# A vision-transformer layer on one core: the one-hot matrix is rounded behind two parts of h, and small weights' lower parts are made behind all of h

## The chip, the core and the metric

The kernel runs on one core of one Trainium2 chip. The metric is the device time of one execution in microseconds (us), as a median over runs. The profile is of one execution, taken by the hardware profiler; its times count from its first instruction.

## The reference

Sixteen images of 96 x 96 become 37 tokens each (36 patches and a class token) of 192 features, so 592 tokens. One transformer layer follows: attention with 12 heads of 16 and a causal mask, a sum with h and a layer norm, then a mixture of 8 experts of which each token takes 2, and again a sum and a layer norm. All is float32.

```python
tok = einsum('bnd,de->bne', patches, W_emb) + b_emb
h = concatenate([cls, tok], axis=1) + pos_embedding
q, k, v = (einsum('bnd,hdk->bhnk', h, W) + b for W, b in ((Wq, bq), (Wk, bk), (Wv, bv)))
weights = softmax(where(causal, q @ k.T, -inf) * scale)
h = layernorm(h + (weights @ v) @ Wo + bo)
logits = h @ Wr + br                      # top 2 of 8 experts, softmax over the two
out = layernorm(h + sum of the two experts' outputs, by their shares)
```

## The kernel before

Features lie on the partitions and tokens along the free dimension. To keep float32 accuracy on TensorE, most operands are held as two parts: an upper part, rounded by ACT to the float32r format (a `Copy` into a tile of that type), and a lower part, the difference, which DVE or POOL makes by a subtraction. A product is then a sum of matmuls over upper and lower parts.

Each engine runs its own list of instructions in the order of the source, and waits on semaphores where it needs another's work. The stages around the change are these.

- **Embedding** (up to about 15 us). PE multiplies six chunks of 128 patch values with `W_emb`, into four banks: two halves of the tokens (296 each) for features 0 to 127 and the same halves for features 128 to 191. SP's DMAs bring, in this order, `W_emb` and x, `wqk_raw`, `sm` (all small constants in one tile), `wv_raw`, `sel_raw` and then the expert weights into a ring of four.
- **h.** For part n of four (n = 0, 1: features 0 to 127, halves 0 and 1; n = 2, 3: features 128 to 191), DVE's `embedded(n)` waits for the bank (`emb_done`), adds positions and bias (L695), and for n = 2, 3 adds the second half of the bank (L703). It posts `res_done`. ACT rounds that part (L536, `h_ahi` or rows 0 to 63 of `h_bst`, posts `h_hi_done`). DVE's `rests(n)` (L712) waits for it and makes the lower part (`h_alo`, or rows 64 to 127 of `h_bst`, posts `h_lo_done`). DVE's order is embedded(0), embedded(1), rests(0), embedded(2), rests(1), embedded(3), rests(2), rests(3).
- **Small weights.** On DVE ahead of `embedded(0)`: positions and biases (L679, L680), `key_bias` (L681), the router weights' lower part in `wr_sb` (L685), `bd_lo` (L687) and `wv_lo` (L689). On ACT ahead of the first L536: the roundings of the same weights, and then `sel_sb` (L530), the one-hot matrix that later spreads the routing shares over the experts' rows; ACT waits for its DMA (`sel_in`).
- **Queries and keys.** PE waits for two parts of h (`h_hi_done` 2) and runs L1060: 16 matmuls on `h_ahi`, 8 on `h_alo`, and after `h_hi_done` 4 and `h_lo_done` 4 the others, 60 in all. ACT adds biases to the queries (L562) and makes two of the keys' twelve head blocks (L556, with `key_bias`); DVE clears part of `values` (memset, L720) and then makes the other ten (L728).
- **Values.** POOL waits for all parts of h and copies each of `h_ahi`, `h_alo`, `h_bst` three times over (L405, `rep_ahi`, `rep_alo`, `rep_bst`). PE's `pair_values(0)` (L1113) needs the three copies and `wv_lo`.
- **Attention.** PE runs `pair_values(0)`, then `scores(0)` (L1092 and L1097; it waits for all queries and all keys), and goes on through eight pairs of images. The experts' stage follows, with `sel_sb` used by the `spreads` behind attention; PE waits for `sel_done` once, after the last projection.

POOL, before the copies, makes the query and key weights' lower parts (L399, `wqk_lo`).

Of the kernel before, what the change touches and what calls it, by code (L numbers as in the profile page):

```python
# [21 lines left out]
F32 = mybir.dt.float32  # L22
# [3 lines left out]
ALU = mybir.AluOpType  # L26
ACT = mybir.ActivationFunctionType
# [11 lines left out]
QG = 3  # L39
# [15 lines left out]
KEYS_ON_ACT = 2  # L55
# [16 lines left out]
COL = {}  # L72
# [7 lines left out]
def part_range(part):  # L80

    a, b = PARTS[part]
    return a * P, min(b * P, TOKENS) - a * P


def build_program(nc, x_t, w_emb, small, w_qk, w_v, w_o, sel, w_experts, out):
    with ExitStack() as ctx:
        def sb(stack, name, shape, dt=F32):
            return stack.enter_context(nc.sbuf_tensor(name, shape, dt))

        def sem(name):
            return ctx.enter_context(nc.semaphore(name))


        sm = sb(ctx, "sm", [P, SMALL])
# [5 lines left out]
        wr_sb = sb(ctx, "wr_sb", [P, 2, 2, EXPERTS], F32R)  # L101
        bd_hi = sb(ctx, "bd_hi", [P, D], F32R)
        bd_lo = sb(ctx, "bd_lo", [P, D], F32R)
# [21 lines left out]
        sel_sb = sb(ctx, "sel_sb", [P, FT * P], F32R)  # L125
# [6 lines left out]
        with ExitStack() as early:  # L132
# [6 lines left out]
            sel_raw = sb(early, "sel_raw", [P, FT * P])  # L139
            wqk_raw = sb(early, "wqk_raw", [P, 2, 2, D])  # L140
            wv_raw = sb(early, "wv_raw", [P, 2, D])
# [5 lines left out]
        with ExitStack() as att:  # L147
# [4 lines left out]
            wv_hi = sb(att, "wv_hi", [P, 2, D], F32R)  # L152
            wv_lo = sb(att, "wv_lo", [P, 2, D], F32R)
            with ExitStack() as proj:
# [6 lines left out]
                key_bias = sb(proj, "key_bias", [P, KEYS_ON_ACT])  # L161
# [29 lines left out]
        we_first_in, we_in, small_in, wqk_in, wv_in, wo_in, sel_in = (  # L191
            sem(n) for n in ("we_first_in", "we_in", "small_in", "wqk_in", "wv_in", "wo_in", "sel_in"))
# [8 lines left out]
        const_done, const_hi_done, const_lo_done, key_bias_done, bu1_done = (  # L201
            sem(n) for n in ("const_done", "const_hi_done", "const_lo_done", "key_bias_done", "bu1_done"))
# [20 lines left out]
        wv_hi_done, wv_lo_done, sel_done = sem("wv_hi_done"), sem("wv_lo_done"), sem("sel_done")  # L223
# [11 lines left out]
        def col(name, rows=P):  # L235
            a, b = COL[name]
            return sm[0:rows, a:b]
# [11 lines left out]
        def router_weights():  # L249
            return sm[:, COL["wr_a"][0]:COL["wr_b"][1]].rearrange("d (r e) -> d r e", r=2)  # L250
# [63 lines left out]
        def slots(t, half):  # L314

            return t.rearrange("d (m p k) -> d p m k", m=MEMBERS, p=PAIRS)[:, 4 * half:4 * half + 4]
# [5 lines left out]
        def by_pair(t):  # L322
            return t.rearrange("d (p m k) -> d p m k", p=PAIRS // 2, m=MEMBERS)
# [148 lines left out]
        def _(act):  # L472
# [53 lines left out]
            act.activation(wv_hi[:], wv_raw[:], ACT.Copy).then_inc(wv_hi_done, 1)  # L526
            act.activation(ident_bf[:], col("ident"), ACT.Copy).then_inc(const_done, 1)
            act.activation(causal_bf[:], col("causal"), ACT.Copy).then_inc(const_done, 1)
            act.wait_ge(sel_in, 16)
            act.activation(sel_sb[:], sel_raw[:], ACT.Copy).then_inc(sel_done, 1)  # L530

            for n in range(4):
                half, res, dst = n % 2, (res_a[:], res_b[0:DB, :])[n // 2], (h_ahi[:], h_bst[0:DB, :])[n // 2]
                cols = slice(half * HALF, (half + 1) * HALF)
                act.wait_ge(res_done, n + 1)
                act.activation(slots(dst, half), by_pair(res[:, cols]), ACT.Copy).then_inc(h_hi_done, 1)  # L536

            def split_hi_piece(k):

                lot, cols = k // 2, slice(k % 2 * PIECE, (k % 2 + 1) * PIECE)  # L540
                act.wait_ge(stage_in[k], 16)
                act.activation(experts_hi[:, lot, cols], stage[:, k % STAGES, :], ACT.Copy).then_inc(split_hi, 1)  # L542
# [72 lines left out]
            for u in range(LAST_STEP):  # L615
                if u < UNITS:
                    part, t = units[u]
                    n = part_range(part)[1]
# [7 lines left out]
                for v in due(u, SPREAD):  # L626
                    if v >= FT:
                        continue
                    n = part_range(units[v][0])[1]
# [27 lines left out]
        def _(dve):  # L657
# [19 lines left out]
            for part, rows in (("a", P), ("b", DB)):  # L677
                pos, bias, cls = (col(f"{n}_{part}", rows) for n in ("pos", "bemb", "cls"))
                dve.tensor_scalar(pos[:, 1:SEQ], pos[:, 1:SEQ], bias, None, ALU.add).then_inc(prep_done, 1)  # L679
                dve.tensor_scalar(pos[:, 0:1], pos[:, 0:1], cls, None, ALU.add).then_inc(prep_done, 1)  # L680
            dve.tensor_scalar(key_bias[:], col("head_mask")[:, 0:KEYS_ON_ACT],  # L681
                              sm[:, COL["bk"][0] + QG - 1:COL["bk"][0] + QG], None, ALU.mult)\
                .then_inc(key_bias_done, 1)
            dve.wait_ge(const_hi_done, 2)
            dve.tensor_tensor(wr_sb[:, :, 1], router_weights(), wr_sb[:, :, 0].bitcast(F32), ALU.subtract)\  # L685
                .then_inc(const_lo_done, 1)
            dve.tensor_tensor(bd_lo[:], col("bd"), bd_hi[:].bitcast(F32), ALU.subtract).then_inc(const_lo_done, 1)  # L687
            dve.wait_ge(wv_hi_done, 1)
            dve.tensor_tensor(wv_lo[:], wv_raw[:], wv_hi[:].bitcast(F32), ALU.subtract).then_inc(wv_lo_done, 1)  # L689
            dve.wait_ge(prep_done, POSITIONS)  # L690

            def embedded(n):
                half, res, rows, part = n % 2, (res_a[:], res_b[0:DB, :])[n // 2], (P, DB)[n // 2], "ab"[n // 2]
                dve.wait_ge(emb_done, n + 1)
                dve.tensor_tensor(  # L695
                    res[:, half * HALF:(half + 1) * HALF].rearrange("d (b k) -> d b k", k=SEQ),
                    bank[n][0:rows, 0:HALF].rearrange("d (b k) -> d b k", k=SEQ),
                    col(f"pos_{part}", rows).unsqueeze(1).broadcast_to([rows, IMAGES // 2, SEQ]),
                    ALU.add).then_inc(res_done if n < 2 else res_b_part, 1)
                if n >= 2:  # L700

                    dve.wait_ge(res_b_part, n - 1)
                    dve.tensor_tensor(res[:, half * HALF:(half + 1) * HALF],  # L703
                                      res[:, half * HALF:(half + 1) * HALF], bank[n][DB:P, 0:HALF], ALU.add)\
                        .then_inc(res_done, 1)

            def rests(n):
                half, res = n % 2, (res_a[:], res_b[0:DB, :])[n // 2]
                hi, lo = ((h_ahi[:], h_alo[:]), (h_bst[0:DB, :], h_bst[DB:P, :]))[n // 2]
                dve.wait_ge(res_done, n + 1)  # L710
                dve.wait_ge(h_hi_done, n + 1)
                dve.tensor_tensor(slots(lo, half), by_pair(res[:, half * HALF:(half + 1) * HALF]),  # L712
                                  slots(hi.bitcast(F32), half), ALU.subtract).then_inc(h_lo_done, 1)

            for n in range(5):
                if n < 4:
                    embedded(n)
                if n >= 1:
                    rests(n - 1)
            dve.memset(values[:, :, :, :, VH * HD:VW], 0.0).then_inc(zero_fill, 1)  # L720
            for g in range(QG):
                dve.wait_ge(qk_ps, 2 * g + 1)
# [684 lines left out]
```

## Time and profile before

| | us |
|---|---|
| median of 3 runs | 126.74 |
| lowest, highest | 126.54, 127.45 |
| the profiled execution, its own time | 126.09 |
| its span, first to last instruction | 124.3 |
| PE busy, by the page (matmuls overlap) | 112.2 (90%) |
| DVE busy | 97.3 (78%) |
| POOL busy | 86.7 (70%) |
| ACT busy | 70.0 (56%) |

The table by stage gives the busy time of each engine in a stretch, the number of instructions in brackets, and TensorE's granted clock as a share of full speed. A row of a timeline is: start, length, engine, line, operation, what is written from what, count; in square brackets the idle time of the engine ahead of it and what ended it, where it was idle. Rows of the chain of waits have start, length, engine, tile and line.

### The profile page before, as it was taken

The page shows a single profiled execution, that of the slowest core. Times are in us where ns is not written, and L with a number is a line of the kernel's source. Part 1 is how long each engine was busy: PE and PEld are TensorE (multiplying, and loading weights), DVE is VectorE, ACT ScalarE, POOL GpSimd, SP SyncE. Part 2 cuts the span into 40 slices and gives each one's busy share as a digit, 9 for nine tenths or more (in the row PEclk, how much of TensorE's full clock was granted, in tenths as well). Part 3 has the DMA queues.
Part 4 walks back from the last instruction along what each step waited for, and adds up shares of the span by engine and source line. Part 5 has one row for each costly group of instructions (what it writes and reads, how often), then busy time and mean ns, then how long its engine had stood idle before and what let it go on. Part 6 is the DMA issues. An engine that isn't in the chain of part 4 may idle for free.

```text
span 124.3 us, 2709 instructions
## 1 busy us (share of the span) xinstructions
PE 112.2 (90%) x943; PEld 105.3 (85%) x943; DVE 97.3 (78%) x244; ACT 70.0 (56%) x158; POOL 86.7 (70%) x93
## 2 busy tenths in 40 slices
PE   6979879999999998999998999979999699999830
PEld 2569779989999987899988999969999699999730
DVE  6559888979977487779979957996699869669661
ACT  4396637836766636886665654547453333872540
POOL 8796945992999858856315967547799997857300
PEclk9999999999999999999999999999999999999996
DMA  3999950017065542200000000000456300000102
GB/s 76 361 394 419 399 191 0 0 20 214 1 143 162 162 120 31 91 0 5 0 0 3 5 3 0 0 0 10 125 178 234 126 0 8 0 3 0 63 0 83
DMA packets 6061, 11.28 MB, mean 91 GB/s; under 512 B 712, under 2 KB 3232, under 8 KB 6048
## 3 DMA queue, kind: packets, MB, share of 16 engines
q1 hardware_dynamic: 6048, 11.12, 27.3%
q8 instruction: 7, 0.11, 0.4%
q14 instruction: 6, 0.05, 0.1%
HBM read 10.65 MB, written 0.47 MB: 89 GB/s over the span
## 4 chain that ended last, share of the span: by engine, by line
PE 48%; DVE 15%; DMA 9%; issue 8%; POOL 6%; SPq 5%; ACT 5%; DVEq 1%; POOLq 0%
PE bank L1198 10%; PE bank L1244 7%; PE bank L1060 7%; PE bank L1113 6%; DMA sel_raw<-sel 6%; PE bank L1097 5%; POOL hid_lo L460 3%; PE bank L1138 3%; POOL glu L451 3%; DMA spread<-route_dram 2%; SPq L332 2%; PE bank L1124 2%; DVE gate L894 2%; DVE up L900 2%; DVE hid L912 2%
## 5 line engine op out<-in xcount | busy, mean ns | idle before, releaser
L451 POOL TENSOR_TENSOR glu<-silu,spread 128x256 f32<-128x256 f32 (+1 forms) x24 | 22.1, 924 | 14.5 <-ACT spread L633 7.1
L417 POOL TENSOR_TENSOR experts_lo<-stage,experts_hi 128x704 fp32r<-128x704 f32 x12 | 20.2, 1686 | 2.6 <-ACT experts_hi L542 1.6
L460 POOL TENSOR_TENSOR hid_lo<-hid,hid_hi 128x256 fp32r<-128x256 f32 (+1 forms) x22 | 18.9, 865 | 1.7 <-ACT hid_hi L613 1.7
L613 ACT ACTIVATE hid_hi<-hid 128x256 fp32r<-128x256 f32 (+1 forms) x24 | 10.8, 451 | 15.8 <-DVE hid L912 15.8
L622 ACT ACTIVATE silu<-gate 128x256 f32<-128x256 f32 (+1 forms) x24 | 10.8, 449 | 12.1 <-DVE gate L894 12.1
L912 DVE SCALAR_TENSOR_TENSOR hid<-up,glu 128x256 f32<-128x256 f32 (+1 forms) x24 | 16.4, 690 | 1.3 <-POOL glu L451 1.2
L894 DVE TENSOR_SCALAR gate<-bank,sm 128x256 f32<-128x256 f32 (+1 forms) x24 | 12.5, 520 | 5.9 <-PE bank L1198 5.8
L1244 PE MATMUL bank<-experts_hi,hid_hi 128*128 128x192 f32 (+1 forms) x60 | 16.3, 271 | 0.6 <-DVE hid_lo L921 0.6
L1244 PE MATMUL bank<-experts_hi,hid_lo 128*128 128x192 f32 (+1 forms) x60 | 16.2, 270 | 0.0
L1244 PE MATMUL bank<-experts_lo,hid_hi 128*128 128x192 f32 (+1 forms) x60 | 16.2, 269 | 0.0
L1198 PE MATMUL bank<-h_ahi,experts_hi 128*128 128x256 f32 (+1 forms) x48 | 14.9, 310 | 0.0
L1198 PE MATMUL bank<-h_bst,experts_lo 128*128 128x256 f32 (+1 forms) x48 | 14.3, 298 | 0.0
L1198 PE MATMUL bank<-h_ahi,experts_lo 128*128 128x256 f32 (+1 forms) x48 | 14.3, 298 | 0.0
L1198 PE MATMUL bank<-h_bst,experts_hi 128*128 128x256 f32 (+1 forms) x48 | 14.3, 297 | 0.0
L1198 PE MATMUL bank<-h_alo,experts_hi 128*128 128x256 f32 (+1 forms) x48 | 14.3, 297 | 0.0
L900 DVE TENSOR_SCALAR up<-bank,bu 128x256 f32<-128x256 f32 (+1 forms) x24 | 12.5, 519 | 1.7 <-PE bank L1198 1.2
L1244 PEld LDWEIGHTS bank<-experts_hi,hid_hi 128*128 128x128 f32 (+1 forms) x60 | 11.0, 183 | 1.0 <-DVE hid_lo L921 1.0
L429 POOL TENSOR_TENSOR probs<-expd,prob_inv 74x444 f32<-74x444 f32 x8 | 7.4, 929 | 5.4 <-DVE prob_inv L769 2.8
L1244 PEld LDWEIGHTS bank<-experts_lo,hid_hi 128*128 128x128 f32 (+1 forms) x60 | 11.0, 183 | 0.0
L1244 PEld LDWEIGHTS bank<-experts_hi,hid_lo 128*128 128x128 f32 (+1 forms) x60 | 10.9, 182 | 0.0
L572 ACT ACTIVATE expd<-shifted 74x444 f32<-74x444 f32 x8 | 4.6, 574 | 10.2 <-DVE shifted L762 10.2
L542 ACT ACTIVATE experts_hi<-stage 128x704 fp32r<-128x704 f32 x12 | 9.3, 780 | 0.0
(168 smaller groups left out, 333.1 us busy)
## 6 DMA issues: line engine op xcount, KB each, us to landing
stage<-w_experts SPq DMA_DIRECT2D x12, 352.0 KB, 3.1
x_raw<-x_t SPq DMA_DIRECT2D x6, 296.0 KB, 5.3
spread<-route_dram SPq DMA_DIRECT2D x8, 168.0 KB, 3.8
sel_raw<-sel SPq DMA_DIRECT2D x1, 768.0 KB, 7.7
spread<-route_dram SPq DMA_DIRECT2D x8, 84.0 KB, 3.7
we_raw<-w_emb SPq DMA_DIRECT2D x1, 480.0 KB, 4.0
wqk_raw<-w_qk SPq DMA_DIRECT2D x1, 384.0 KB, 6.5
out<-result SPq DMA_DIRECT2D x2, 192.0 KB, 2.0
```

The source lines that it names most:

```text
L417: pool.tensor_tensor(experts_lo[:, lot, cols], stage[:, k % STAGES, :], experts_hi[:, lot, cols].bitcast(F32), ALU.subtract).then_inc(spli ...
L451: pool.tensor_tensor(glu[:, r, 0:n], silu[:, r, 0:n], spread[:, spread_slot(u), 0:n], ALU.mult)\
L460: pool.tensor_tensor(hid_lo[:, r, 0:n], hid[:, r, 0:n], hid_hi[:, r, 0:n].bitcast(F32), ALU.subtract).then_inc(hid_lo_done, 1)
L542: act.activation(experts_hi[:, lot, cols], stage[:, k % STAGES, :], ACT.Copy).then_inc(split_hi, 1)
L613: act.activation(hid_hi[:, r, 0:n], hid[:, r, 0:n], ACT.Copy).then_inc(hid_hi_done, 1)
L622: act.activation(silu[:, u % RING, 0:n], gate[:, u % GU_RING, 0:n], ACT.Silu, scale=ALPHA)\
L894: dve.tensor_scalar(gate[:, r, 0:n], bank[GATE_BANK[u % 2]][:, 0:n], sm[:, COL["bg"][0] + t:COL["bg"][0] + t + 1], LIMIT, ALU.add, ALU.min)\
L900: dve.tensor_scalar(up[:, r, 0:n], bank[UP_BANK[u % 2]][:, 0:n], bu1[:, t:t + 1], LIMIT + 1.0, ALU.add, ALU.min).then_inc(up_done, 1)
L912: dve.scalar_tensor_tensor(out=hid[:, r, 0:n], in0=up[:, u % GU_RING, 0:n], scalar=1.0 - LIMIT, in1=glu[:, r, 0:n], op0=ALU.max, op1=ALU.m ...
L1060: mm = pe.matmul(bank[QK_BANK[n]][:, 0:HALF], wt[:, w, r, g, wc], h[:, hc], start=(h is h_ahi and m == 0 and wt is wqk_hi), stop=(h is h_b ...
L1198: mm = pe.matmul(ps, wt[:, lot, w], h[:, t0:t0 + n], start=(k == 0), stop=(k == 4))
L1244: mm = pe.matmul(acc(i), h[:, u % RING, cols], wt[:, t // TL, down_weights(t)], start=False, stop=(t == FT - 1 and k == 2), skip_group_che ...
```

## The change

On ACT, the wait for `sel_in` and the rounding of `sel_sb` go from in front of the first rounding of h to behind the second (n = 1). On DVE, the wait for the positions, `embedded`, `rests` and their loop go in front of `key_bias`, the router weights' lower part, `bd_lo` and `wv_lo`; these four now stand behind `rests(3)`, in front of the memset of `values`. No instruction is added or taken away. The removed copy of the two functions is the same text as the added one and is cut here.

```diff
--- before.py
+++ after.py
@@ -526,14 +526,15 @@
             act.activation(wv_hi[:], wv_raw[:], ACT.Copy).then_inc(wv_hi_done, 1)
             act.activation(ident_bf[:], col("ident"), ACT.Copy).then_inc(const_done, 1)
             act.activation(causal_bf[:], col("causal"), ACT.Copy).then_inc(const_done, 1)
-            act.wait_ge(sel_in, 16)
-            act.activation(sel_sb[:], sel_raw[:], ACT.Copy).then_inc(sel_done, 1)
 
             for n in range(4):
                 half, res, dst = n % 2, (res_a[:], res_b[0:DB, :])[n // 2], (h_ahi[:], h_bst[0:DB, :])[n // 2]
                 cols = slice(half * HALF, (half + 1) * HALF)
                 act.wait_ge(res_done, n + 1)
                 act.activation(slots(dst, half), by_pair(res[:, cols]), ACT.Copy).then_inc(h_hi_done, 1)
+                if n == 1:
+                    act.wait_ge(sel_in, 16)
+                    act.activation(sel_sb[:], sel_raw[:], ACT.Copy).then_inc(sel_done, 1)
 
             def split_hi_piece(k):
 
@@ -678,6 +679,36 @@
                 pos, bias, cls = (col(f"{n}_{part}", rows) for n in ("pos", "bemb", "cls"))
                 dve.tensor_scalar(pos[:, 1:SEQ], pos[:, 1:SEQ], bias, None, ALU.add).then_inc(prep_done, 1)
                 dve.tensor_scalar(pos[:, 0:1], pos[:, 0:1], cls, None, ALU.add).then_inc(prep_done, 1)
+            dve.wait_ge(prep_done, POSITIONS)
+
+            def embedded(n):
+                half, res, rows, part = n % 2, (res_a[:], res_b[0:DB, :])[n // 2], (P, DB)[n // 2], "ab"[n // 2]
+                dve.wait_ge(emb_done, n + 1)
+                dve.tensor_tensor(
+                    res[:, half * HALF:(half + 1) * HALF].rearrange("d (b k) -> d b k", k=SEQ),
+                    bank[n][0:rows, 0:HALF].rearrange("d (b k) -> d b k", k=SEQ),
+                    col(f"pos_{part}", rows).unsqueeze(1).broadcast_to([rows, IMAGES // 2, SEQ]),
+                    ALU.add).then_inc(res_done if n < 2 else res_b_part, 1)
+                if n >= 2:
+
+                    dve.wait_ge(res_b_part, n - 1)
+                    dve.tensor_tensor(res[:, half * HALF:(half + 1) * HALF],
+                                      res[:, half * HALF:(half + 1) * HALF], bank[n][DB:P, 0:HALF], ALU.add)\
+                        .then_inc(res_done, 1)
+
+            def rests(n):
+                half, res = n % 2, (res_a[:], res_b[0:DB, :])[n // 2]
+                hi, lo = ((h_ahi[:], h_alo[:]), (h_bst[0:DB, :], h_bst[DB:P, :]))[n // 2]
+                dve.wait_ge(res_done, n + 1)
+                dve.wait_ge(h_hi_done, n + 1)
+                dve.tensor_tensor(slots(lo, half), by_pair(res[:, half * HALF:(half + 1) * HALF]),
+                                  slots(hi.bitcast(F32), half), ALU.subtract).then_inc(h_lo_done, 1)
+
+            for n in range(5):
+                if n < 4:
+                    embedded(n)
+                if n >= 1:
+                    rests(n - 1)
             dve.tensor_scalar(key_bias[:], col("head_mask")[:, 0:KEYS_ON_ACT],
                               sm[:, COL["bk"][0] + QG - 1:COL["bk"][0] + QG], None, ALU.mult)\
                 .then_inc(key_bias_done, 1)
@@ -687,36 +718,6 @@
             dve.tensor_tensor(bd_lo[:], col("bd"), bd_hi[:].bitcast(F32), ALU.subtract).then_inc(const_lo_done, 1)
             dve.wait_ge(wv_hi_done, 1)
             dve.tensor_tensor(wv_lo[:], wv_raw[:], wv_hi[:].bitcast(F32), ALU.subtract).then_inc(wv_lo_done, 1)
-            dve.wait_ge(prep_done, POSITIONS)
-
...
-            for n in range(5):
-                if n < 4:
-                    embedded(n)
-                if n >= 1:
-                    rests(n - 1)
             dve.memset(values[:, :, :, :, VH * HD:VW], 0.0).then_inc(zero_fill, 1)
             for g in range(QG):
                 dve.wait_ge(qk_ps, 2 * g + 1)
```

## Rows read from the trace of the kernel before

**Rows 1.** Table by stage: PE, PEld, DVE, ACT, POOL busy, clock, DMA share, GB/s.

```profile
15.00:16.40 1.40, 0.00 (x0) 0.03 (x1) 0.38 (x1) 1.26 (x3) 1.24 (x3) 1.00 1.04 399
16.40:26.20 9.80, 9.78 (x70) 9.23 (x70) 9.09 (x19) 6.41 (x12) 6.81 (x6) 1.00 0.07 26
26.20:58.00 31.80, 31.05 (x343) 29.13 (x343) 24.92 (x66) 19.67 (x46) 24.38 (x19) 1.00 0.34 93
```

**Rows 2.** Chain of work that ended last, 5 to 32 us: start, length, what.

```profile
6.36 7.71 DMA sel_raw<-sel
...
16.41 3.50 PE bank L1060 x24
19.92 5.13 PE bank L1060 x36
```

**Rows 3.** Timeline of ACT, rounding of the one-hot matrix and of h.

```profile
14.09 1.49 ACT L530 ACTIVATE sel_sb<-sel_raw 128x1536 fp32r<-128x1536 f32 x1 [1.04 <-DMA sel_raw<-sel]
15.48 0.78 ACT L536 ACTIVATE h_ahi<-res_a 128x296 fp32r<-128x296 f32 x2
17.39 0.46 ACT L536 ACTIVATE h_bst<-res_b 64x296 fp32r<-64x296 f32 x1 [1.13 <-DVE res_b L703]
```

**Rows 4.** Timeline of DVE, the four constants and the first part of h.

```profile
13.19 0.21 DVE L681 TENSOR_SCALAR key_bias<-sm 128x2 f32<-128x2 f32 x1
13.32 0.16 DVE L685 TENSOR_TENSOR wr_sb<-sm,wr_sb 128x16 fp32r<-128x16 f32 x1
13.40 0.34 DVE L687 TENSOR_TENSOR bd_lo<-sm,bd_hi 128x192 fp32r<-128x192 f32 x1
13.67 0.54 DVE L689 TENSOR_TENSOR wv_lo<-wv_raw,wv_hi 128x384 fp32r<-128x384 f32 x1
14.14 0.45 DVE L695 TENSOR_TENSOR res_a<-bank,sm 128x296 f32<-128x296 f32 x1
```

**Rows 5.** Timeline of DVE, lower parts of h, then memset and keys.

```profile
16.02 0.47 DVE L712 TENSOR_TENSOR h_alo<-res_a,h_ahi 128x296 fp32r<-128x296 f32 x1 [1.06 <-ACT h_ahi L536]
...
18.75 0.47 DVE L712 TENSOR_TENSOR h_bst<-res_b,h_bst 64x296 fp32r<-64x296 f32 x1
...
19.32 0.46 DVE L712 TENSOR_TENSOR h_bst<-res_b,h_bst 64x296 fp32r<-64x296 f32 x1
...
20.05 0.91 DVE L720 MEMSET values<- 111x1024 f32 x1 [0.28 <-issue]
21.00 5.03 DVE L728 TENSOR_SCALAR keys<-bank,sm 128x296 f32<-128x296 f32 x10
```

**Rows 6.** Timeline of POOL, first and last of the three copies of h.

```profile
19.93 1.69 POOL L405 TENSOR_SCALAR rep_ahi<-h_ahi 128x1776 fp32r<-128x1776 f32 x1 [2.99 <-DVE h_bst L712]
...
23.24 1.70 POOL L405 TENSOR_SCALAR rep_bst<-h_bst 128x1776 fp32r<-128x1776 f32 x1
```

**Rows 7.** Timeline of all engines ahead of the first scores (PEld: weight loads).

```profile
24.99 0.17 PEld L1113 LDWEIGHTS bank<-wv_hi,rep_ahi 128*111 128x111 f32 x1 [0.17 <-POOL rep_bst L405]
...
25.09 1.04 ACT L562 ACTIVATE queries<-bank,sm 64x296 f32<-64x296 f32 x2 [0.26 <-PE bank L1060]
...
26.20 0.11 PEld L1092 LDWEIGHTS bank<-causal_bf,ident_bf 74*74 74x74 bf16 x1 [0.17 <-issue]
```

**Rows 8.** Timeline of PE, last embedding matmul of the first bank.

```profile
13.71 0.30 PE L1025 MATMUL bank<-x_lo,we_sb 128*128 128x296 f32 x1
```

**Rows 9.** Timelines of POOL and DVE where both subtract; line L673: duration ns min/median/max.

```profile
13.20 1.48 POOL L399 TENSOR_TENSOR wqk_lo<-wqk_raw,wqk_hi 128x192 fp32r<-128x192 f32 x1
...
15.08 0.59 POOL L399 TENSOR_TENSOR wqk_lo<-wqk_raw,wqk_hi 128x192 fp32r<-128x192 f32 x1
...
7.96 1.27 POOL L383 TENSOR_TENSOR we_sb<-we_raw,we_sb 128x256 fp32r<-128x256 f32 x1
...
8.56 1.31 DVE L673 TENSOR_TENSOR x_lo<-x_raw,x_hi 128x592 fp32r<-128x592 f32 x1
...
L673 DVE TENSOR_TENSOR x_lo<-x_raw,x_hi x6: 760/902/1310, 4.9 to 11.4; 128x592 fp32r<-128x592 f32 x6
```

More of the change, by code:

```diff
@@ L680, in _ @@
                 dve.tensor_scalar(pos[:, 0:1], pos[:, 0:1], cls, None, ALU.add).then_inc(prep_done, 1)
[L681 to L689, printed above, removed]
             dve.wait_ge(prep_done, POSITIONS)
@@ L719, in _ @@
                     rests(n - 1)
+            dve.tensor_scalar(key_bias[:], col("head_mask")[:, 0:KEYS_ON_ACT],
+                              sm[:, COL["bk"][0] + QG - 1:COL["bk"][0] + QG], None, ALU.mult)\
+                .then_inc(key_bias_done, 1)
+            dve.wait_ge(const_hi_done, 2)
+            dve.tensor_tensor(wr_sb[:, :, 1], router_weights(), wr_sb[:, :, 0].bitcast(F32), ALU.subtract)\
+                .then_inc(const_lo_done, 1)
+            dve.tensor_tensor(bd_lo[:], col("bd"), bd_hi[:].bitcast(F32), ALU.subtract).then_inc(const_lo_done, 1)
+            dve.wait_ge(wv_hi_done, 1)
+            dve.tensor_tensor(wv_lo[:], wv_raw[:], wv_hi[:].bitcast(F32), ALU.subtract).then_inc(wv_lo_done, 1)
             dve.memset(values[:, :, :, :, VH * HD:VW], 0.0).then_inc(zero_fill, 1)
```

## Prediction

> **What bounds the kernel now.** I read the page first for the whole span, then the table by stage, the chain of work that ended last, and the timelines of ACT, DVE, POOL and PE around the stretch that the change touches (12 to 27 us). The table by stage [rows 1] shows one hole in TensorE's work: from 15.0 to 16.4 us it runs no matmul, at a granted clock of 1.00. Behind it TensorE is busy 9.78 of 9.80 us, and from 26.2 to 58 us 31.05 of 31.80. So a delay ahead of the first `scores` reaches the end nearly whole, and so does a gain there.
>
> The chain [rows 2] explains the hole: `sel_raw` lands at 14.07, ACT rounds it (1.49 us), then rounds both halves of the first 128 rows of h, and the query/key matmuls L1060 start at 16.41. ACT's timeline [rows 3] shows why h waited: `embedded(0)` had ended at about 14.6 on DVE [rows 4], but its rounding started at 15.48, behind `sel_sb`. The reader should therefore see about 0.9 us to be had at this point. The question is which engine is next.
>
> For that I look at what released the first `scores` (L1092) at 26.20. Three things came to an end just ahead of it: the last queries on ACT at 26.13, ten `keys` instructions on DVE at 21.00 + 5.03 = 26.03, and `pair_values(0)`, whose weight loads began at 24.99, released by POOL's `rep_bst` [rows 5, 6, 7]. Query/key matmuls, queries and copies all move earlier with h. DVE's keys do not: they run without a gap, and start when DVE has finished h, then a memset.
>
> **The change part by part.**
>
> *ACT.* `sel_sb` goes behind the second rounding of h. `embedded(0)` needs the first bank of the embedding, whose last matmul ends at 13.71 + 0.30 = 14.01 [rows 8]; before, DVE reached it at 14.14 behind the constants. So it starts at about 14.06, 0.08 earlier, and ends at 14.51; the second ends at 14.91. ACT's first rounding starts at 14.54, not 15.48; the second waits for its sum, starts at 14.94 and with some 0.43 ends at 15.37, where the pair ended at 15.48 + 0.78 = 16.26 [rows 3]. PE followed 0.15 after that (16.41), so L1060 starts at about 15.5: 0.9 us earlier.
>
> The wait for `sel_in` now stands at 15.37, and the data landed at 14.07, so it costs nothing. Queued behind it are ACT's roundings of the last 64 rows. `sel_sb` takes 1.49, to about 16.8, where the third sum is ready at 16.45 (17.39 before, less the 0.94 worked out below): ACT is some 0.3 late there. That is hidden: DVE's `rests(2)` has two further instructions in front of it and comes only at 18.75 - 0.94 = 17.81 [rows 5], against a rounded part ready at 16.8 + 0.46 = 17.26. Without that cover it would cost 0.3. `sel_sb` itself is wanted only behind all of attention. No DMA moves and no queue of SP or POOL is passed.
>
> *DVE up to the last rest.* `rests(0)` came at 16.02, 0.54 behind the start of ACT's first rounding [rows 3, 5]; it now comes at 15.08, 0.94 earlier. All that follows to the last `rests(3)` has the same instructions and lengths. Its end moves from 19.32 + 0.46 = 19.78 to 18.84.
>
> *DVE behind it.* The four constants (`key_bias`, `wr`'s, `bd_lo`, `wv_lo`) are moved from in front of `embedded(0)` to here. They took from 13.19 to 13.67 + 0.54 = 14.21, so 1.02 us [rows 4]. In the old place they stood largely in a wait for PE (until 14.01), so moving them gains the 0.08 above. In the new place they lie on DVE's way to the keys. Their end is 18.84 + 1.02 = 19.86, about where `rests(3)` ended before (19.78). Their readers have time: `key_bias` is read by ACT with the last key group, the router's weights behind attention, `wv_lo` by `pair_values(0)` at 24 us or later.
>
> Then the memset of 0.91 and the keys. Before, 0.28 us without a named releaser lay between `rests(3)` and the memset [rows 5]. If that is the memset's own, it comes again: memset at 20.14, keys at 21.08, their end at 26.11, 0.08 later than before. If it is gone, the end is 25.83. If in addition the first constant pays such a gap, 26.39. I take 26.11, since the gap stood right in front of the memset.
>
> *POOL and PE.* `rep_ahi` started 0.15 behind the last rest (19.93), so now at about 19.00, amid the constants. The nearest row for that meeting is an earlier `wqk_lo` at 13.20: it took 1.48 us against 0.59 for the same shape at 15.08, 0.89 more, and ended at 14.68, just behind `wv_lo`'s 14.21 plus the greater part of its own length [rows 9]. DVE's constants had their usual lengths. By that row POOL is kept out until `wv_lo` ends at 19.86 and its three copies (1.69 to 1.70 each) end between 24.0 (no delay) and 24.9 (all of it lost). PE has its 60 L1060 matmuls, which ended at 19.92 + 5.13 = 25.05 [rows 2], done at about 24.1, and `pair_values(0)` loads its last weights 1.0 us behind the copies, by 26.0 at the latest. That lies beside the keys. If POOL were another 0.2 later, it would set the start.
>
> *Sum.* The first `scores` followed ACT's queries by 0.07 (26.13 to 26.20). Queries now end near 25.2, so the keys release it: 26.11 + 0.07 = 26.18, with 25.90 and 26.46 as the ends. Against 26.20 that is -0.02 us (-0.30 to +0.26). Of the 0.9 us that h gains, nothing is left: the constants take it back on DVE, and PE's hole moves from 15 us to the stretch ahead of the first `scores`. The profiled execution took 126.09 (span 124.3 and 1.8 around it); the median of the runs shown is 126.74, so 0.65 more. The sum gives 126.1 for the execution and **126.7** for the median.
>
> *Where the trace has two answers.* With other neighbours POOL got in between two DVE instructions: the `x_lo` at 8.56 took 1.31 against 0.76 at the least, since the POOL subtraction from 7.96, itself held up by the `x_lo` before, went first and ended at 9.23 [rows 9]. So a pending POOL instruction may pass the next DVE one, and it did not at 13.20. The Trainium skill (SBUF — State Buffer, section "Who interferes with whom") states that a VectorE instruction with two SBUF inputs and a GpSimd instruction that reads SBUF exclude each other for the whole instruction, and that the order of issue decides who is blocked. By that rule `rep_ahi`, issued ahead of `wv_lo`, would go first, which is the first rival below; the row at 8.56 agrees, the one at 13.20 does not.
>
> **The rivals.**
>
> 1. *Slower: `wv_lo` waits for a whole copy of POOL.* `bd_lo` is issued at about 18.84 + 0.21 = 19.05 and ends at 19.39; POOL asks from 19.00 on; `wv_lo` is issued at about 19.3. If POOL goes in at that point, as at 8.56, `rep_ahi` ends between 19.00 + 1.69 = 20.69 and 0.3 later, and `wv_lo` about 0.5 behind, at 21.2 to 21.5 instead of 19.86. Memset, keys and `scores` are 1.35 to 1.65 late: 128.05 to 128.35, I say 128.2. It decides when POOL's request wins against the DVE instruction in line. If `bd_lo` loses too, another copy of 1.7: 129.9; with the `wr` part as well 131.6. For it: 8.56. Against it: in 13.20 to 14.21 the very same four instructions kept POOL out.
>
> 2. *The whole gain.* Were the keys not on the path, `scores` would start when `pair_values(0)` allows, with copies 0.9 earlier at about 25.3: 0.9 less, 125.8. For it: the hole of [rows 1] does shrink by 0.9. Against it: keys take 5.03 without a gap, and would have to start at 20.1, when the constants are barely done and the memset still ahead.
>
> 3. *The change doesn't do what it says:* ACT's late `sel_sb` delays the last 64 rows of h. It needs 0.55 us of cover gone (17.26 against 17.81). Price up to 0.3: 127.0; it stays in the forecast's own range.
>
> **How the numbers follow.** Forecast with its bounds (third rival included) 0.60: own range 126.4 to 127.0. First rival with one copy 0.25, with two or three 0.08. Whole gain, or most of it, 0.07. The predicted time is the forecast's, 126.7. Forecast and one copy together make 0.85, so the range is 126.3 to 128.4. A measurement of this kernel tells about 1% from no change: 125.5 and 128.0. Faster by over 1% asks for more than the whole 0.9: 0.02. Slower by over 1%: the two- and three-copy cases and two thirds of the one-copy case, whose price stands just over the line: 0.25. Within 1%: 0.73.
>
> **What would show it.** Right: `h_ahi` at about 14.55 and L1060 at 15.5; `sel_sb` from 15.3; `rests(3)` ending near 18.84; constants of usual length behind it, `rep_ahi` lengthened by up to 0.9; keys starting between 20.8 and 21.4 and the first `scores` near 26.2, released by DVE with PE idle in front. Wrong: a `bd_lo` or `wv_lo` of 1.5 us or more with an unlengthened `rep_ahi` (first rival); keys starting at 20.1 (second); `rests(2)` waiting for ACT (third). The prediction also falls if the shift at 26.2 does not last to the end, which [rows 1] speak against.

## The result, and the profile after

The changed kernel takes 131.8 us in the median (130.65 to 133.54, 10 runs), the kernel before in the same session 126.66. The ratio is 1.0389, with a 95% interval of 1.0345 to 1.0433: slower by 3.9%. The profiled execution took 132.23 us (span 130.4), against 126.09 (124.3). Some executions, of the kernel before too by their time and mean clock, have one more spell at half clock (51 to 55 us in e1's profile), worth some 1.7 us between e1's times of 125.4 to 125.7 and of 127.1 to 127.2.

The order of the instructions is as described, and h is early, as intended. ACT's timeline of the changed kernel:

```profile
14.96 0.82 ACT L534 ACTIVATE h_ahi<-res_a 128x296 fp32r<-128x296 f32 x2 [1.81 <-DVE res_a L687]
15.69 1.48 ACT L537 ACTIVATE sel_sb<-sel_raw 128x1536 fp32r<-128x1536 f32 x1
17.07 0.43 ACT L534 ACTIVATE h_bst<-res_b 64x296 fp32r<-64x296 f32 x1
```

The roundings start at 14.96 instead of 15.48 [rows 3], in an execution in which the embedding itself was 0.34 later (its first bank ended at 14.35, not 14.01 [rows 8]). `sel_sb` follows and delays nobody. Now DVE's timeline behind it, in the order of time:

```profile
18.81 0.46 DVE L704 TENSOR_TENSOR h_bst<-res_b,h_bst 64x296 fp32r<-64x296 f32 x1
19.31 0.23 DVE L712 TENSOR_SCALAR key_bias<-sm 128x2 f32<-128x2 f32 x1
19.44 0.17 DVE L716 TENSOR_TENSOR wr_sb<-sm,wr_sb 128x16 fp32r<-128x16 f32 x1
19.53 1.84 DVE L718 TENSOR_TENSOR bd_lo<-sm,bd_hi 128x192 fp32r<-128x192 f32 x1
21.29 2.04 DVE L720 TENSOR_TENSOR wv_lo<-wv_raw,wv_hi 128x384 fp32r<-128x384 f32 x1
23.49 0.91 DVE L721 MEMSET values<- 111x1024 f32 x1 [0.16 <-issue]
24.43 0.59 DVE L729 TENSOR_SCALAR keys<-bank,sm 128x296 f32<-128x296 f32 x1
```

`rests(3)` ends at 19.27, 0.5 before its old place [rows 5]. Then `bd_lo` takes 1.84 us and `wv_lo` 2.04, where they took 0.34 and 0.54 [rows 4]. POOL's timeline over the same stretch says why:

```profile
19.43 1.72 POOL L405 TENSOR_SCALAR rep_ahi<-h_ahi 128x1776 fp32r<-128x1776 f32 x1 [2.99 <-DVE h_bst L704]
21.12 1.79 POOL L405 TENSOR_SCALAR rep_alo<-h_alo 128x1776 fp32r<-128x1776 f32 x1
22.89 1.99 POOL L405 TENSOR_SCALAR rep_bst<-h_bst 128x1776 fp32r<-128x1776 f32 x1
```

The two take turns. `rep_ahi` goes first and ends at 21.15; `bd_lo`, which started 0.1 us behind it, ends at 21.37, 0.2 behind the copy's end. Then `rep_alo` goes, to 22.91, and `wv_lo` ends at 23.33. Each of the two waited for a copy to end and paid 1.5 us for it. The copies themselves lost 0.03, 0.1 and 0.3 against 1.69 [rows 6]. The keys start at 24.43, not 21.00. PE's timeline ahead of the first scores:

```profile
25.89 0.26 PE L1114 MATMUL bank<-wv_lo,rep_bst 128*111 128x192 f32 x1
29.61 0.56 PE L1093 MATMUL bank<-causal_bf,ident_bf 74*74 74x444 bf16 x1 [3.46 <-DVE keys L729]
```

PE is through with `pair_values(0)` at 26.15, as before, and waits 3.46 us for DVE's keys. The first `scores` come 3.4 us late (26.23 before). The last 2.7 us of the loss are in the table by stage, with the columns of [rows 1]:

```profile
15.00:16.40 1.40, 0.78 (x6) 0.57 (x5) 1.15 (x4) 1.40 (x3) 1.32 (x3) 1.00 1.03 397
16.40:26.20 9.80, 9.37 (x69) 8.75 (x67) 9.37 (x15) 7.08 (x13) 6.81 (x6) 1.00 0.07 24
26.20:58.00 31.80, 27.67 (x282) 25.79 (x284) 23.26 (x55) 15.05 (x34) 20.35 (x17) 0.89 0.33 92
...
26.00:28.70 2.70, 0.15 (x2) 0.00 (x0) 2.70 (x7) 0.00 (x0) 2.27 (x2) 1.00 0.30 74
28.70:35.50 6.80, 5.89 (x26) 5.48 (x27) 4.39 (x10) 1.52 (x3) 0.03 (x1) 0.50 0.25 77
35.50:42.00 6.50, 6.50 (x71) 6.28 (x70) 5.31 (x12) 3.23 (x7) 5.50 (x5) 1.00 0.23 61
```

The hole from 15.0 to 16.4 is half filled, and a larger one has opened in front of 29.6. In it the granted clock falls to 0.50 (1.2 GHz) at 28.7 and comes back at 35.5. The last pair's `scores` come at 51.64, 22.0 us behind the first; before it was 19.3. So 3.4 us at the first scores and 2.7 at half clock make the 6.1 by which this profiled execution is longer; from there on nothing more is lost.

### The profile page after: what moved, and what is told of

It reads as the page before. It is cut to its first block, busy times and chain, and to the rows that moved or that the text cites. A ratio compares the mean times of both kernels' runs of the same rounds, so it can differ in the third digit from the quotient of the medians.

```text
span 130.4 us, 2709 instructions
## 1 busy us (share of the span) xinstructions
PE 114.5 (88%) x943; PEld 107.3 (82%) x943; DVE 100.7 (77%) x244; ACT 69.6 (53%) x158; POOL 87.0 (67%) x93
## 4 chain that ended last, share of the span: by engine, by line
PE 45%; DVE 24%; issue 7%; DMA 7%; POOL 7%; ACT 4%; SPq 2%; DVEq 1%; POOLq 0%
PE bank L1199 9%; PE bank L1245 7%; PE bank L1114 6%; PE bank L1098 6%; PE bank L1026 5%; DMA we_raw<-w_emb 4%; DVE keys L729 4%; POOL hid_lo L460 3%; DMA spread<-route_dram 3%; PE bank L1139 3%; POOL glu L451 2%; PE bank L1093 2%; PE bank L1125 2%; DVE gate L895 2%; DVE up L901 2%
## 5 line engine op out<-in xcount | busy, mean ns | idle before, releaser
L913 DVE SCALAR_TENSOR_TENSOR hid<-up,glu 128x256 f32<-128x256 f32 (+1 forms) x24 | 16.4, 691 | 1.3 <-POOL glu L451 1.2
L753 DVE TENSOR_REDUCE top_score<-bank 74x12 f32<-74x444 f32 x8 | 4.9, 617 | 7.2 <-PE bank L1098 7.2
```

Source lines behind the costliest of these rows:

```text
L913: dve.scalar_tensor_tensor(out=hid[:, r, 0:n], in0=up[:, u % GU_RING, 0:n], scalar=1.0 - LIMIT, in1=glu[:, r, 0:n], op0=ALU.max, op1=ALU.m ...
```

## The experiments

The theory (A below) was that POOL's copies of h and DVE's subtractions of two operands in SBUF exclude each other, and that this, and TensorE's clock after the wait, is the whole loss. The main rivals were that the late `sel_sb` delays the keys, that the constants are slow in their new place for another reason, and that the half clock does not come from the wait.

### Each half alone

```diff
 # e1_act_only: the kernel before, and on ACT
-            act.wait_ge(sel_in, 16)
-            act.activation(sel_sb[:], sel_raw[:], ACT.Copy).then_inc(sel_done, 1)
             for n in range(4):
...
+                if n == 1:
+                    act.wait_ge(sel_in, 16)
+                    act.activation(sel_sb[:], sel_raw[:], ACT.Copy).then_inc(sel_done, 1)
 # e2_dve_only: the changed kernel with exactly these lines as they were before
```

> The ACT half of the change alone: sel_sb is rounded behind the second part of h, the four constants stay in front of embedded(0). Theory A (POOL's copies hold up bd_lo and wv_lo only where these stand behind rests(3)): rests(3) ends 0.9 us earlier, memset and keys follow it at once, the first scores come at about 25.3 instead of 26.2, and the time is 125.8 us (ratio 0.993). Theory B (the late rounding of sel_sb is what delays the keys, through ACT): the last two parts of h come late, and the time is above 127.5 us.

> The DVE half alone: sel_sb stays in front of the first part of h, the constants go behind rests(3). Theory A: rests(3) ends near 19.8 as before, POOL's copies start 0.15 behind it amid the constants, bd_lo and wv_lo take about 1.8 and 2.0 us, the first scores come 10.3 us behind rests(3), at about 30.1, TensorE falls to half clock, and the time is about 133 us. Theory B: without the late sel_sb the constants cost at most their own 1.0 us: 127.7 us.

ACT's half alone gives 125.48 us against 126.1, a ratio of 0.9982 (0.9936 to 1.0027): not told from the kernel before. DVE's half alone gives 133.31, 1.0589 (1.0556 to 1.0622). So the ACT half is harmless, and the DVE half has all of the loss; theory B falls twice. The medians of e1 and of the kernel before differ by 0.6 us, as much as the first scores below, but the interval does not tell them apart. In e2 the first scores come at 30.07 (30.1 expected), 0.46 later than in the changed kernel; the rest of the 2.0% between the two ratios is not in these two traces. From the timelines of e1's DVE and PE:

```profile
15.09 0.81 DVE L713 TENSOR_TENSOR h_alo<-res_a,h_ahi 128x296 fp32r<-128x296 f32 x1 [0.22 <-ACT h_ahi L534]
...
19.46 0.91 DVE L721 MEMSET values<- 111x1024 f32 x1 [0.28 <-issue]
...
25.64 0.35 PE L1093 MATMUL bank<-causal_bf,ident_bf 74*74 74x444 bf16 x1
```

The first scores come at 25.64, 0.6 earlier than before, but not at the 25.3 that was expected: the first lower part of h took 0.81 us against 0.47 [rows 5], while POOL's third `wqk_lo` ran from 14.99 to 15.58. That is another meeting of the same kind, 0.34 us long. In e2, from DVE's timeline, the two constants are long again without the late `sel_sb`:

```profile
19.99 1.84 DVE L717 TENSOR_TENSOR bd_lo<-sm,bd_hi 128x192 fp32r<-128x192 f32 x1
21.75 2.03 DVE L719 TENSOR_TENSOR wv_lo<-wv_raw,wv_hi 128x384 fp32r<-128x384 f32 x1
```

### The meeting taken away, three ways

```diff
 # the changed kernel, and on POOL ahead of the three copies of h
+            pool.wait_ge(wv_lo_done, 1)       # e3_copies_wait
+            pool.wait_ge(const_lo_done, 2)    # e6_wait_bd
 # e7_one_input: the changed kernel, and on DVE
-            dve.tensor_tensor(bd_lo[:], col("bd"), bd_hi[:].bitcast(F32), ALU.subtract)
+            dve.tensor_tensor(bd_lo[:], bank[3][:, 0:D], bd_hi[:].bitcast(F32), ALU.subtract)
...
-            dve.tensor_tensor(wv_lo[:], wv_raw[:], wv_hi[:].bitcast(F32), ALU.subtract)
+            for r in range(2):
+                ins = dve.tensor_tensor(wv_lo[:, r], bank[3][:, 0:D], wv_hi[:, r].bitcast(F32), ALU.subtract)
+            ins.then_inc(wv_lo_done, 1)
```

> The whole change, but POOL's three copies of h also wait for wv_lo, so that no copy runs beside the constants. Theory A: bd_lo and wv_lo take their usual 0.34 and 0.54, the copies start about 1.2 us behind rests(3) and end near 25.1, the first scores come near 26.3, the clock stays at full speed, and the time is about 126.8 us. Rival C (the constants are long in their new place for another reason, such as where they stand behind rests(3)): bd_lo and wv_lo stay near 2 us and the time is 131 us or more.

> The whole change, with POOL's copies also waiting for bd_lo, so that rep_ahi is issued while wv_lo runs. Theory A: wv_lo keeps its 0.54 us, rep_ahi waits for it (about 0.3 to 0.5 us more than 1.69), the keys start as if there were no copies, at about 1.2 us behind wv_lo's end, the first scores near 26.3, and the time is that with the copies behind all constants or a little less: 126.4 to 127.0 us. Rival: wv_lo is held up all the same and the time is 129 us.

> The whole change, but bd_lo and wv_lo (in two halves) are made from one operand in SBUF and one in PSUM, of the same sizes; the values of these two weights, and so the output, are then other ones. Copies and constants overlap as in the changed kernel. Theory A (it is the second operand in SBUF that meets POOL's copies): each of the three instructions takes 0.35 us or so, the copies take 1.69, the first scores come near 26.4 and the clock stays at 1.00. Rival C (any DVE work beside the copies is slow there): they take 1.5 us or more each and the first scores come at 29 us or later.

With the copies behind the constants (e3), the time is 127.63 us where 126.8 was expected, a ratio of 1.0126 (1.0104 to 1.0148); the profiled execution took 126.41. From e3's timelines:

```profile
19.38 0.35 DVE L719 TENSOR_TENSOR bd_lo<-sm,bd_hi 128x192 fp32r<-128x192 f32 x1
19.65 0.55 DVE L721 TENSOR_TENSOR wv_lo<-wv_raw,wv_hi 128x384 fp32r<-128x384 f32 x1
...
20.39 1.69 POOL L406 TENSOR_SCALAR rep_ahi<-h_ahi 128x1776 fp32r<-128x1776 f32 x1 [4.87 <-DVE wv_lo L721]
...
26.48 0.36 PE L1094 MATMUL bank<-causal_bf,ident_bf 74*74 74x444 bf16 x1
```

The constants have their usual lengths in the new place: it is not the place. The first scores come at 26.48, near the 26.3 expected. e6, with `rep_ahi` issued while `wv_lo` runs, gives 1.0039 (1.0 to 1.0077), 127.09 us. From e6's timelines:

```profile
20.05 0.55 DVE L721 TENSOR_TENSOR wv_lo<-wv_raw,wv_hi 128x384 fp32r<-128x384 f32 x1
...
20.33 1.83 POOL L406 TENSOR_SCALAR rep_ahi<-h_ahi 128x1776 fp32r<-128x1776 f32 x1 [3.62 <-DVE bd_lo L719]
```

`wv_lo` keeps its length, and the copy is 0.14 longer. The first scores come at 26.89, not at the 26.3 expected, in an execution in which `rests(3)` ended at 19.53; in e3 it ended at 19.13, and in both the first scores follow some 7.35 us behind. These two are what the prediction's sum describes, a kernel in which POOL gives way.

e7 lets copies and constants overlap, but takes one operand from PSUM, so the two weights and the output get other values than the layer's:

```profile
18.99 1.73 POOL L405 TENSOR_SCALAR rep_ahi<-h_ahi 128x1776 fp32r<-128x1776 f32 x1 [3.00 <-DVE h_bst L704]
...
19.19 0.36 DVE L718 TENSOR_TENSOR bd_lo<-bank,bd_hi 128x192 fp32r<-128x192 f32 x1
19.47 0.61 DVE L721 TENSOR_TENSOR wv_lo<-bank,wv_hi 128x192 fp32r<-128x192 f32 x2
```

With a copy running beside them all the time, the subtractions take 0.36 and twice 0.35; the first scores come at 26.06, and the one time is 125.98 us. So in these two subtractions it is the second operand in SBUF that waits for the copy, not DVE work as such. The Trainium skill (SBUF — State Buffer, section "Who interferes with whom") says that a VectorE instruction with at most one SBUF input, outside the modes that use two ports, does not contend with GpSimd; this run agrees.

### TensorE kept busy in the wait

```diff
 # e4_pe_busy: the changed kernel, and on PE
             pair_values(0)
+            for _ in range(13):
+                pe.matmul(bank[3][:, :], zeros_bf[:, 0:P], zeros_bf[:], start=True, stop=True)
```

> The whole change, and 13 idle matmuls of 512 columns on PE between pair_values(0) and the first scores, into a bank that nobody reads then: they fill most of the wait of 3.5 us. Theory A with the clock: bd_lo and wv_lo are as long as in the changed kernel, the first scores come when they did there, but the granted clock stays at 1.00 behind them, and the time is about 2.7 us less, 129.1 us. Rival D (the half clock does not come from PE's wait, or costs nothing at the end): 131.8 us.

It takes 129.41 us, a ratio of 1.0245 (1.0198 to 1.0291), where the changed kernel had 1.0389. From e4's timeline of PE, and its table by stage from the first scores on:

```profile
25.69 2.98 PE L1252 MATMUL bank<-zeros_bf 128*128 128x512 bf16 x13
29.32 0.35 PE L1093 MATMUL bank<-causal_bf,ident_bf 74*74 74x444 bf16 x1 [0.64 <-DVE keys L729]
...
29.30:36.00 6.70, 6.68 (x59) 6.48 (x60) 5.72 (x13) 2.85 (x5) 2.21 (x2) 1.00 0.16 51
```

The first scores are as late as in the changed kernel (`bd_lo` and `wv_lo` took 1.84 and 2.04 again), but the clock stays at 1.00, and the eighth `scores` come 19.3 us behind the first, as before the change. So the half clock comes from the wait; it is worth 2.7 us in the trace and 1.4% (1.0389 less 1.0245), some 1.8 us, in the times. Rival D falls.

### Who goes first

Why had the constants kept POOL out at 13.20 [rows 9] and not here? Five kernels, each with one execution, shift who is issued when. The kernel before, once beside each, took 128.01 us (e9, e10) and 127.86 (e11, e12), so the readings rest on the timelines and not on the times. The diff leaves out the declarations of `scratch`, `spare` and `spare_done`.

```diff
 # the changed kernel, and on POOL ahead of the copies
+            pool.wait_ge(const_lo_done, 1)    # e5_wait_wr
+            pool.wait_ge(key_bias_done, 1)    # e9_wait_key
+            pool.tensor_tensor(scratch[:], h_ahi[:, 0:D].bitcast(F32), h_alo[:, 0:D].bitcast(F32),
+                               ALU.subtract).then_inc(pool_zero, 1)    # e10_pool_subtract
 # e12_key_later: the changed kernel, and on DVE ahead of key_bias
+            dve.tensor_scalar(spare[:], col("cls_a"), col("bemb_a"), None, ALU.add).then_inc(spare_done, 1)
 # e11_key_last: the kernel before, key_bias moved from in front of the other three constants to behind them
```

> The whole change, with POOL's copies also waiting for the router weights' lower part (the second of the four constants), so that rep_ahi is issued while bd_lo runs and before wv_lo is. Theory A (a waiting POOL copy passes the DVE instruction that is issued after it): bd_lo has its usual 0.34 us, wv_lo takes about 2.0 us behind rep_ahi, one copy's length is lost instead of two, the first scores come 1.5 us earlier than in the changed kernel. Rival E (a run of DVE instructions that has begun keeps POOL out to its end, as the kernel before did at 13.20): bd_lo and wv_lo both have their usual lengths, and rep_ahi is 0.5 to 0.8 us longer than 1.69.

> The whole change, with POOL's copies also waiting for key_bias, the first of the four constants. rep_ahi is then issued about 0.3 us later than in the changed kernel relative to the constants: while bd_lo runs, some 0.1 us before wv_lo is issued. Theory A (whichever side was issued first goes first at a handover): bd_lo 0.34 us, rep_ahi starts its work behind bd_lo, wv_lo waits for it and takes about 2.0 us, first scores near 27.8. Rival E (DVE instructions that stand in line keep POOL out): bd_lo and wv_lo have their usual lengths, rep_ahi takes 2.1 us or more, first scores near 26.4.

In e5 the copy was issued within 0.01 us of `wv_lo`, later than planned. From e5's timelines:

```profile
19.53 0.55 DVE L721 TENSOR_TENSOR wv_lo<-wv_raw,wv_hi 128x384 fp32r<-128x384 f32 x1
...
19.53 2.10 POOL L406 TENSOR_SCALAR rep_ahi<-h_ahi 128x1776 fp32r<-128x1776 f32 x1 [3.34 <-DVE wr_sb L717]
```

DVE went first, the copy lost 0.4, no time is lost at the keys, and the run took 126.29 us. That is the picture that rival E had forecast; with the two issued together it does not decide between E and issue order. (In the changed kernel the router weights' part, recorded 0.01 us behind `rep_ahi`, kept its length too, 0.17; in e12 below `key_bias`, 0.01 behind as well, did not.) In e9 the copy came 0.08 ahead of `wv_lo`. From e9's:

```profile
19.21 1.70 POOL L406 TENSOR_SCALAR rep_ahi<-h_ahi 128x1776 fp32r<-128x1776 f32 x1 [3.28 <-DVE key_bias L713]
...
19.29 2.03 DVE L721 TENSOR_TENSOR wv_lo<-wv_raw,wv_hi 128x384 fp32r<-128x384 f32 x1
```

and e9's timeline of PE and table by stage:

```profile
27.61 0.56 PE L1094 MATMUL bank<-causal_bf,ident_bf 74*74 74x444 bf16 x1 [1.81 <-DVE keys L730]
...
26.20:29.30 3.10, 1.69 (x7) 1.60 (x8) 1.72 (x4) 0.00 (x0) 1.73 (x2) 0.71 0.52 130
29.30:36.00 6.70, 6.70 (x55) 6.41 (x54) 5.91 (x13) 3.35 (x6) 2.74 (x3) 0.88 0.14 48
```

Now POOL went first, `wv_lo` paid 1.5 us, and the first scores came at 27.61 (27.8 expected): rival E falls. The run took 130.65, with a granted clock of 0.50 from 28 to 30 us and again from 55 to 58. Between the two lie 0.08 us of issue time and 1.25 us at the first scores. The Trainium skill (SBUF — State Buffer, section "Who interferes with whom") has it that the order of issue decides; e9 agrees.

> The whole change, with a POOL subtraction of 192 columns (the form of wqk_lo, into a tile of its own) in front of the copies, issued when rep_ahi was in the changed kernel, just before the router weights' part. Theory A (issue order): the subtraction goes first, bd_lo waits for it (about 0.9 us), wv_lo then waits for rep_ahi (2.0 us), and the copies alternate with the constants as before. Rival F (a POOL instruction with two inputs is kept out by the whole run of constants, as wqk_lo at 13.20 in the kernel before): bd_lo and wv_lo have their usual lengths, the subtraction takes 1.2 us or more, first scores near 26.4.

> The whole change, with one more DVE instruction of one column in front of key_bias, so that rep_ahi is issued within some 0.02 us of key_bias, as wqk_lo was at 13.20 in the kernel before, and 0.1 us before the next constant. Theory G: POOL's copy now waits for all four constants, rep_ahi is about 2.5 us long, bd_lo and wv_lo have their usual lengths, first scores near 26.5. Theory A alone: rep_ahi goes first, the router weights' part, bd_lo and wv_lo each wait for a copy, and the first scores come at 31 us or later.

In e10 a subtraction of POOL, issued at 18.97, went first too. From its timelines:

```profile
18.97 0.67 POOL L404 TENSOR_TENSOR scratch<-h_ahi,h_alo 128x192 fp32r<-128x192 f32 x1 [2.96 <-DVE h_bst L707]
...
19.08 0.77 DVE L721 TENSOR_TENSOR bd_lo<-sm,bd_hi 128x192 fp32r<-128x192 f32 x1
19.77 2.04 DVE L723 TENSOR_TENSOR wv_lo<-wv_raw,wv_hi 128x384 fp32r<-128x384 f32 x1
```

`bd_lo` waits for the subtraction and `wv_lo` for `rep_ahi`, as theory A had it (131.16 us); rival F, that a POOL instruction with two inputs gives way, falls. e12 puts `rep_ahi` and `key_bias` together; from its timelines:

```profile
18.94 1.69 POOL L406 TENSOR_SCALAR rep_ahi<-h_ahi 128x1776 fp32r<-128x1776 f32 x1 [2.99 <-DVE h_bst L705]
...
18.95 1.71 DVE L714 TENSOR_SCALAR key_bias<-sm 128x2 f32<-128x2 f32 x1
20.56 0.16 DVE L718 TENSOR_TENSOR wr_sb<-sm,wr_sb 128x16 fp32r<-128x16 f32 x1
20.65 1.84 DVE L720 TENSOR_TENSOR bd_lo<-sm,bd_hi 128x192 fp32r<-128x192 f32 x1
22.41 2.03 DVE L722 TENSOR_TENSOR wv_lo<-wv_raw,wv_hi 128x384 fp32r<-128x384 f32 x1
```

Three constants now pay a copy each. The first scores come at 30.73 and the run takes 133.2: theory G falls, and theory A was near (31 or later), though the third to pay is `key_bias`, of two columns and with one tensor as input, and not the router weights' part, which was issued between two copies. So a second tensor in SBUF, the reason in e7, is not the only one for which a DVE instruction waits for a copy.

> The kernel before, with key_bias moved from in front of the other three constants to behind them, all still ahead of embedded(0). POOL's second wqk_lo is then issued at about the time of the router weights' part and before bd_lo. Theory G (at 13.20 it was key_bias, issued 13 ns ahead, that put POOL behind the whole run of constants): now POOL's subtraction goes in, 0.6 to 0.7 us long, and bd_lo takes about 0.8 us. Rival H (the early place of the constants keeps POOL out whatever stands first): bd_lo and wv_lo keep their usual lengths and the subtraction takes 1.3 us or more again.

From e11's timelines, in the constants' old place:

```profile
12.96 0.16 DVE L682 TENSOR_TENSOR wr_sb<-sm,wr_sb 128x16 fp32r<-128x16 f32 x1
13.04 0.34 DVE L684 TENSOR_TENSOR bd_lo<-sm,bd_hi 128x192 fp32r<-128x192 f32 x1
13.31 0.54 DVE L686 TENSOR_TENSOR wv_lo<-wv_raw,wv_hi 128x384 fp32r<-128x384 f32 x1
...
12.97 1.35 POOL L399 TENSOR_TENSOR wqk_lo<-wqk_raw,wqk_hi 128x192 fp32r<-128x192 f32 x1
```

POOL is kept out again, although it was issued 0.34 ahead of `wv_lo`. It ends 0.47 behind `wv_lo`; in the kernel before and in e1 that was 0.47 and 0.46. So the row at 13.20 was no accident and not due to `key_bias` (theory G falls here as well), and issue order does not explain it: in that place the measurement goes against the rule just named. What keeps POOL out there stays open.

### The memset out of the way as well

```diff
 # e8_act_memset: e1_act_only, and on DVE
                 dve.tensor_tensor(x_lo[:, c % X_RING, :], ...).then_inc(x_lo_done, 1)
+                if c == 0:
+                    dve.memset(values[:, :, :, :, VH * HD:VW], 0.0).then_inc(zero_fill, 1)
...
-            dve.memset(values[:, :, :, :, VH * HD:VW], 0.0).then_inc(zero_fill, 1)
```

> The ACT half alone, and the memset of values goes from in front of the keys into DVE's idle time behind the first x_lo. Theory A (the keys release the first scores, POOL's copies and pair_values(0) are next by 0.2 us or so): keys start with the first query/key bank, at about 20.1 instead of 20.4, the first scores come 0.2 to 0.3 us earlier than with the ACT half alone, released by PE's own pair_values(0), and the time is 0.2 us below that kernel's 125.5. If PE released them already, the time is the same.

The keys start at 20.06 as expected, but the first scores only at 25.55, 0.1 earlier than in e1, and all of e8's execution was some 0.1 earlier (`rests(3)` ended at 19.10, in e1 at 19.18): nothing was gained. The ratio is 0.9971 (0.9924 to 1.0018). Neither e1 nor e8 is told from the kernel before.

## Why the prediction was wrong

**The hole and its cause** were right: h was held by `sel_sb`, and the ACT half alone moves the first scores from 26.23 to 25.64.

**ACT, DVE up to the last rest:** right. L1060 started at 15.93 and `rests(3)` ended at 19.27; less the embedding's 0.34 that is 15.6 and 18.9, where 15.5 and 18.84 were forecast. The late rounding cost nothing.

**The keys as the next limit:** right. In every run above the first scores follow the keys or `pair_values(0)`, and the changed kernel's wait is named after the keys. The gap in front of the memset was 0.16 us, between the 0.28 taken and none.

**The failed step** is the one under "POOL and PE": "By that row POOL is kept out until `wv_lo` ends at 19.86". POOL was not kept out. The four constants took 4.02 us (19.31 to 23.33) instead of 1.02, and that is the 3.0 us by which the sum was short at this place. The row at 13.20 was the nearest by its instructions, but it was one row against the one at 8.56. What e9 and e10 show for the new place is issue order: in the changed kernel `rep_ahi` was issued 0.16 behind `rests(3)`, `bd_lo` 0.26 behind it. Both times could be read from the forecast itself (19.00 and 19.05), and by issue order they pointed to the first rival with two copies. Why the old place behaves otherwise stays open.

**The first rival** was the mechanism; its cases with two copies (129.9 us) and with three held a chance of 0.08 together. Its price was right for the first scores (3.2 forecast, 3.4 measured, of which 3.0 are the constants and most of the rest is the later embedding of that execution), but it left out the clock. The prediction had noted a granted clock of 1.00 through the hole of 1.4 us and had not asked what a wait of over 3 us would do: 1.8 to 2.7 us more. The two copies alone would have put the time outside the range; the clock took it further. That the 131.6 us named for three copies lie near the 131.8 measured is luck: two constants paid, and the rest was the clock.

**The whole gain** and **the change not doing what it says** did not come about, as argued.

## What to carry to other kernels

Work moved out of a stall must be priced against what runs beside it in its new place: here two DVE subtractions of 0.34 and 0.54 us, with both operands in SBUF, met POOL's copies of 1.7 us, and each paid 1.5 us. Where such meetings can't be avoided, let the short side be issued first: a wait of POOL for the constants (e6) took the ratio from 1.039 to 1.004. And a wait that grows on TensorE is to be priced with its clock; 2.7 of the 6.1 us lost in the trace came after the wait was over.

## What had not been expected of the hardware

A difference of 0.08 us in issue (e5 against e9) decides which side waits for the other's instruction. A DVE instruction of two columns with one tensor as input can wait 1.5 us for a POOL copy as well (e12: `key_bias` 1.71 against 0.21). In the kernel before and in e11, a POOL subtraction that was issued 0.3 us and more ahead of `wv_lo` still waited for it, which no run here explains. At the end of a wait of TensorE of 1.8 us in e9 the granted clock fell to 0.50; after the 1.4 us in the kernel before it stayed at 1.00.
